# A GNN layer on one core: when x is copied, nine raw groups, PSUM banks of the edge loop, and the order of store and eviction

## The diff under test

The copy of x to the output is issued by ScalarE after the third step of the P split, instead of two steps after the end of the x part of the first stage. NRAW is 9 instead of 8. The messages of all groups use one PSUM bank and the transposed scan another, where each had two in turn, and the waits of TensorE are made one group stricter. The bank that this leaves free holds a copy of the row 1 to 42, which the comparison that builds L now reads from PSUM. In ScalarE's loop the eviction of group s - 1 comes ahead of the store of group s - 2.

```diff
--- before.py
+++ after.py
@@ -49,7 +49,7 @@
     PS = 3
     RS = 4
 
-    NRAW = 8
+    NRAW = 9
     NSTEP = NB + NRAW
     assert NRAW <= RING
 
@@ -136,7 +136,9 @@
 
         bank = [ctx.enter_context(nc.psum_tensor(f"bank{i}", [P, GE], f32)) for i in range(8)]
         hT_ps, q_ps, p_ps, col_ps = bank[0:2], bank[2:4], bank[4:6], bank[6:8]
-        A_ps, M_ps, ST_ps, sel_ps = bank[0:2], bank[2:4], bank[4:6], bank[6:8]
+        A_ps, M_ps, ST_ps, sel_ps = bank[0:2], bank[2], bank[3], bank[6:8]
+
+        iota_free_ps = bank[4][:, 0:WN]
 
         S_ = {n: sem(n) for n in """
             dve_init pool_init ident_ready weights_in wdiff_ready src_in dst_in edges_memset base_in bias_in
@@ -493,8 +495,6 @@
                     q_out(s - 2)
                 if s == 1:
                     small_loads()
-                if s == NB + 2:
-                    copy_x()
 
             for b in range(NB):
                 n, c, k = tiles_of(b), b % PS, b % 2
@@ -503,6 +503,8 @@
                 act.activation(p_part[:, c, 0:n, 0, :], p_ps[k][0:NP, 0:n * F].rearrange("p (t f) -> p t f", f=F), ACT.Copy).then_inc(S_["p_hi"], 1)
                 act.wait_ge(S_["p_sub"], b + 1)
                 act.activation(p_part[:, c, 0:n, 1, :], p_rest[:, k, 0:n, :], ACT.Copy).then_inc(S_["p_mid"], 1)
+                if b == 2:
+                    copy_x()
 
             for half in range(2):
                 act.wait_ge(S_["rel_T"], half + 1)
@@ -520,7 +522,7 @@
                 act.wait_ge(S_["tr_done"], g + 1)
                 wait(act, "sel_done", g - 1)
                 wait(act, "released", g - 1)
-                act.activation(ST[:, g % 2, :, 0:F], ST_ps[g % 2][:, :].rearrange("p (t f) -> p t f", f=F),
+                act.activation(ST[:, g % 2, :, 0:F], ST_ps[:, :].rearrange("p (t f) -> p t f", f=F),
                                ACT.Copy).then_inc(S_["st_evac"], 1)
 
             def store_window(g):
@@ -534,10 +536,10 @@
             for s in range(NG + 2):
                 if s < NG:
                     hidden(s)
+                if 1 <= s <= NG:
+                    evacuate(s - 1)
                 if s >= 2:
                     store_window(s - 2)
-                if 1 <= s <= NG:
-                    evacuate(s - 1)
 
         @block.tensor
         def _(pe):
@@ -615,14 +617,14 @@
 
             def messages(g):
                 pe.wait_ge(S_["h_done"], g + 1)
-                wait(pe, "scan_done", g - 1)
-                pe.matmul(M_ps[g % 2][:, :], w2_sb[:, :], H[:, g % 2, :], start=True, stop=True).then_inc(S_["m_done"], 1)
+                wait(pe, "scan_done", g)
+                pe.matmul(M_ps[:, :], w2_sb[:, :], H[:, g % 2, :], start=True, stop=True).then_inc(S_["m_done"], 1)
 
             def turn(g):
                 pe.wait_ge(S_["scan_done"], g + 1)
-                wait(pe, "st_evac", g - 1)
+                wait(pe, "st_evac", g)
                 for t in range(GT):
-                    i = pe.transpose(ST_ps[g % 2][:, t * P:(t + 1) * P], S[:, g % 2, t * P:(t + 1) * P], ident[:, :])
+                    i = pe.transpose(ST_ps[:, t * P:(t + 1) * P], S[:, g % 2, t * P:(t + 1) * P], ident[:, :])
                 i.then_inc(S_["tr_done"], 1)
 
             def select(g):
@@ -757,6 +759,8 @@
             dve.wait_ge(S_["rel_col_ready"], 2)
             dve.wait_ge(S_["dve_init"], 6)
             dve.wait_ge(S_["bias_in"], 48)
+            dve.tensor_copy(iota_free_ps, iota_free1[:, :]).then_inc(S_["dve_init"], 1)
+            dve.wait_ge(S_["dve_init"], 7)
 
             def one_hot(g):
                 dve.wait_ge(row_in[g % AHEAD], 16 * (g // AHEAD + 1))
@@ -768,7 +772,7 @@
                 r, m = g // GR, (g % GR) * GT
                 wait(dve, "sel_done", g - 1)
                 dve.tensor_tensor(L[:, g % 2, :, :],
-                                  iota_free1[:, :].rearrange("p (o w) -> p o w", o=1).to_broadcast([P, GT, WN]),
+                                  iota_free_ps.rearrange("p (o w) -> p o w", o=1).to_broadcast([P, GT, WN]),
                                   rel_last_col[:, r, m:m + GT].rearrange("p (t o) -> p t o", o=1).to_broadcast([P, GT, WN]),
                                   ALU.is_equal).then_inc(S_["L_done"], 1)
 
@@ -778,7 +782,7 @@
                 wait(dve, "tr_done", g - 1)
                 wait(dve, "scan_done", g)
                 initial = 0.0 if g == 0 else S[:, 1 - k, GE - 1:GE]
-                dve.tensor_tensor_scan(S[:, k, :], rowbuf[:, g % AHEAD, 1, :], M_ps[k][:, :], initial, ALU.add, ALU.max
+                dve.tensor_tensor_scan(S[:, k, :], rowbuf[:, g % AHEAD, 1, :], M_ps[:, :], initial, ALU.add, ALU.max
                                        ).then_inc(S_["scan_done"], 1)
 
             def finish(g):
```

## The computation

```python
def reference(x, src, dst, W1, b1, W2, b2):      # x (6250, 128), 100000 edges, dst sorted
    h = relu(layernorm(x))                       # no scale or shift, eps 1e-5
    feat = concatenate([h[dst], h[src] - h[dst]], axis=-1)
    m = relu(feat @ W1 + b1) @ W2 + b2           # W1 (256, 128), W2 (128, 128)
    out = segment_max(m, dst, num_segments=6250) # 0 where a node has no edge
    return x + out
```

## Baseline

| what | before |
|---|---|
| median of 3 runs | 1024.59 us (1024.03 to 1025.94) |
| profiled execution, its own time | 1024.31 us |
| its span | 1022.5 us |
| TensorE matmul busy | 840.8 us (82%) |
| VectorE busy | 524.5 us (51%) |
| ScalarE busy | 312.8 us (31%) |
| GpSimd busy | 751.6 us (74%) |
| chain that ended last, largest shares | PE 29%, POOL 19%, DMA 17%, ACT 14%, issue 12% |

### Its profile

How to read it: one execution, slowest core, us unless ns; L and a number is a source line. 1 busy time by engine, 2 the same in 40 slices (tenths; PEclk the granted TensorE clock), 3 DMA queues, 4 the chain that set the end, 5 groups by cost and what they waited for, 6 DMA issues and landing times.

```text
span 1022.5 us, 18102 instructions
## 1 busy us (share of the span) xinstructions
PE 840.8 (82%) x4860; PEld 554.4 (54%) x4860; DVE 524.5 (51%) x1278; ACT 312.8 (31%) x528; POOL 751.6 (74%) x791
## 2 busy tenths in 40 slices
PE   4674888888888888888888888888888878788886
PEld 3663555555555555555555555555555545455553
DVE  5874454555555554555555455455444545444453
ACT  4863222223222223222322222222222222222222
POOL 5557777777777777777777777777777777777773
PEclk9985899999999999999999999999999999999999
DMA  9568444444444444444444444445444444434331
GB/s 218 178 213 263 119 132 125 126 133 126 126 132 129 125 129 126 127 132 132 124 128 132 128 124 131 124 129 132 121 117 128 124 116 121 119 114 125 115 87 33
DMA packets 109177, 134.52 MB, mean 132 GB/s; under 512 B 50266, under 2 KB 67492, under 8 KB 108886
## 3 DMA queue, kind: packets, MB, share of 16 engines
q1 hardware_dynamic: 71642, 73.96, 26.0%
q0 software_dynamic: 25024, 51.30, 18.4%
q10 hardware_dynamic: 12408, 8.09, 2.7%
HBM read 120.63 MB, written 15.82 MB: 133 GB/s over the span
## 4 chain that ended last, share of the span: by engine, by line
PE 29%; POOL 19%; DMA 17%; ACT 14%; issue 12%; ACTq 5%; DVE 2%; SPq 0%; POOLq 0%; DVEq 0%
POOL G L305 19%; PE bank L613 14%; PE bank L633 13%; DMA out_dram<-res 12%; ACT ST L523 7%; ACT H L517 6%; ACTq L530 2%; ACTq L527 2%; DMA G<-q_table,idx_all 2%; DMA p_planes<-p_part 2%; DMA end_row<-in_dst_dram 1%; DMA x_sb<-in_x_dram 1%; PE bank L559 1%; PE bank L569 1%; DVE p_rest L751 0%
## 5 line engine op out<-in xcount | busy, mean ns | idle before, releaser
L305 POOL DMA_INDIRECT G<-q_table,idx_all x752 | 722.0, 960 | 241.8 <-issue 236.4
L781 DVE TENSOR_TENSOR_SCAN S<-rowbuf,S,bank 128x512 f32<-128x512 bf16 x195 | 249.6, 1280 | 436.1 <-PE bank L619 436.1
L633 PEld LDWEIGHTS bank<-ST,L 128*42 128x42 f32 x1568 | 160.8, 118 | 245.5 <-ACT ST L523 245.4
L517 ACT ACTIVATE H<-bank,b_col 128x512 f32<-128x512 f32 x196 | 134.8, 688 | 481.4 <-PE bank L613 478.6
L633 PE MATMUL bank<-ST,L 128*42 128x129 f32 x1568 | 212.3, 277 | 82.7 <-ACT ST L523 82.5
L613 PE MATMUL bank<-ident,G 128*128 128x128 f32 x1564 | 228.7, 290 | 26.1 <-DMA G<-q_table,idx_all 25.8
L619 PE MATMUL bank<-H,w_sb 128*128 128x512 f32 x392 | 222.8, 651 | 24.2 <-ACT H L517 0.7
L613 PEld LDWEIGHTS bank<-ident,G 128*128 128x128 f32 x1564 | 191.7, 193 | 67.1 <-DMA G<-q_table,idx_all 37.4
L523 ACT ACTIVATE ST<-bank 128x512 f32<-128x512 f32 x196 | 117.1, 597 | 187.2 <-DMA out_dram<-res 155.5
L625 PE MATMUL bank<-ident,S 128*128 128x128 f32 x784 | 119.0, 275 | 0.0
L619 PEld LDWEIGHTS bank<-H,w_sb 128*128 128x128 f32 x392 | 59.3, 190 | 99.8 <-ACT H L517 99.8
(11 more groups left out here) (72 smaller groups left out, 205.9 us busy)
## 6 DMA issues: line engine op xcount, KB each, us to landing
rowbuf<-rows_dram SPq DMA_DIRECT2D x196, 256.0 KB
G<-q_table,idx_all POOLq DMA_INDIRECT x752
p_win<-p_planes SPq DMA_DIRECT2D x196, 31.5 KB
out_dram<-res ACTq DMA_DIRECT2D x196, 21.0 KB
x_win<-in_x_dram SPq DMA_DIRECT2D x195, 21.0 KB
p_planes<-p_part SPq DMA_DIRECT2D x12, 336.0 KB
out_dram<-in_x_dram ACTq DMA_DIRECT2D x1, 3125.0 KB, 12.0
q_table<-q_rows SPq DMA_DIRECT2D x12, 224.0 KB
```

The lines of the kernel that those rows point to most:

```text
L305: pool.indirect_dma_start(G[:, c, t, :], None, q_table[:, :], idx_of(g * GT + t)).then_inc(signal, 16)
L517: act.activation(H[:, g % 2, :], A_ps[g % 2][:, :], ACT.Relu, bias=b1_col[:, :]).then_inc(S_["h_done"], 1)
L633: i = pe.matmul(sel_ps[g % 2][0:WN, 0:F + 1], L[:, g % 2, t, :], ST[:, g % 2, t, :], start=(t == 0), stop=(t == GT - 1))
L781: dve.tensor_tensor_scan(S[:, k, :], rowbuf[:, g % AHEAD, 1, :], M_ps[k][:, :], initial, ALU.add, ALU.max).then_inc(S_["scan_done"], 1)
```

## Timing with the edit

Run time went down by 0.92%.

The changed kernel takes 1014.74 us (median of 4 runs, 1014.29 to 1015.28) against 1024.31 us for the kernel before in the paired runs (1021.99 to 1025.94). The ratio is 0.9908, 95% interval 0.9888 to 0.9929, which is 9.6 us less. The span of the profiled execution went from 1022.5 to 1012.5 us.

A forecast was written before the change was run, and what follows sets the result against it. GpSimd, issuing the indirect gathers, was taken to set the end. Of 10 us gained the ring left some 5.5; with 1 us from the row in PSUM, less half a microsecond at the last store but one, it predicted 1018 us, range 1012.5 to 1021.5.

The forecast's parts named there:

- GpSimd's gathers set the end, and the loop has time to spare: Whole kernel: GpSimd needs 5.05 us for a group of four gathers, the loop using them turns in 4.45 us.
- the eviction moved up: ScalarE's loop, eviction ahead of the store: worth about 0.4 us a group there and nearly nothing at the end.
- The single banks for messages and scan add no wait: TensorE in the loop: no real wait added, since it already waits for the same scan and eviction earlier.
- The ninth raw group spares 5.05 us of gathers: GpSimd in the q phase: a ninth raw group takes out four gathers, 5.05 us.
- the full ring: GpSimd at group 20's gather, which needs group 0 consumed: a wait of 4.6 us, leaving some 5.5 of 10 us.
- The gathers from q start about 5 us earlier without the copy beside the last stores of q: Start of GpSimd's gathers from q: at about 52.5 instead of 57.48 with the copy of x away, another 5 us.
- The copy delays the loop by 6 us: P split before the loop: the copy shares DMA engines with the stores of P, whose end opens the loop; 6 us.
- the extra raw step: Before the loop: the step added by the ninth raw group delays the P split by 2.1 us.
- The slower outcome that the prediction feared: Stores of P held up 15 us or more, group 0 ends 17 us later, GpSimd stopped: 1028 us; slower, chance 0.04.
- its two gains: Gathers before group 20: 5.05 us from the ninth raw group and another 5 us from the earlier start, together 10 us.
- The row in PSUM may spare 1 us in all: GpSimd's gathers: the iota row in PSUM may spare a few that run over 0.95 us, 1 us in all.
- The last store but one slips by 0.5 us: End of the kernel: the last store but one slips by half a microsecond behind the last eviction.

## Review

### Why the prediction held, and where its steps failed

The main cause of the 9.6 us is the row of L in PSUM. Put into the kernel before, with only the one bank for messages that frees its place, it gave 1016.01 us, ratio 0.9906, against 0.9908 for the whole change. The changed kernel with the row back in SBUF took 1032.97 us, and with the store put back ahead of the eviction in both, 1022.13 us in SBUF against 1014.70 in PSUM. It works through GpSimd: the 703 distances between gathers, from the first of group 20 to the last, took 888.03 us before and 879.09 us after, 8.94 us less.

- **GpSimd's gathers set the end, and the loop has time to spare.** This held. The changed loop turned in 4.00 us where it had taken about 4.5 us (both from 200 to 300 us), and with the store put back ahead of the eviction, which slowed it to 4.56 us, the kernel took 1014.70 us against 1014.74. So the eviction moved up is worth 0.56 us a group to the loop (0.4 was forecast) and nothing at the end.
- **The single banks for messages and scan add no wait.** This held as far as the end shows: the kernel before with one bank for messages and the row in PSUM took 1016.01 us, and its loop turned in about 4.5 us from 200 to 300 us, as before. The single bank of the scan was not tried alone.
- **The ninth raw group spares 5.05 us of gathers.** This failed. With eight raw groups the changed kernel took 1013.24 us, no longer than with nine. The four gathers were spared, and GpSimd spent the time waiting at the full ring: 6.96 us with nine groups, 0.52 us with eight. It failed because of the moved copy, as far as the runs show: with nine groups and the copy at its old place the ring made no wait and the time was 1012.08 us, with eight groups and that place, and the old order and scan banks, 1016.01 us. The ninth group was not tried alone there.
- **The gathers from q start about 5 us earlier without the copy beside the last stores of q.** The start came at 53.33 us instead of 57.48, within 1 us of the 52.5 forecast. It scatters, though: at 53.3 to 56.3 us in the five profiled kernels with the moved copy, at 57.5 to 59.3 in the three with the copy at its old place. It brought nothing, for the same reason.
- **The copy delays the loop by 6 us.** This term was too small. Relu of group 0 began at 117.44 instead of 104.64 us, 12.8 us later. With the copy alone back at its old place it began at 108.59 us and the kernel took 1012.08 us, so the copy delays the loop by 8.85 us: behind it the split of P waited 4.56 and 9.17 us for its stores. The other 3.95 us, from 104.64 to 108.59, came with the ninth group and the rest of the change, where the prediction had 2.1 us for the extra raw step. The full ring was forecast to take back 4.6 us of 10. Of the 9.2 us that the ninth group and the earlier start stand for (5.05 and 4.15) 7.2 were lost again, 6.7 of them at the ring (its 6.96 less the 0.30 that stand before every gather), and group 20 was gathered 1.99 us earlier, not 5.5. The slower outcome that the prediction feared, a ring that takes more than was gained, did not come. The prediction had also read the gather at 118.33 us as the first of group 20, which is the next one, at 119.58; and 118.33 less its two gains is 108.3 us, not 108.1.
- **The row in PSUM may spare 1 us in all.** This is the step of the sum that failed most: it spared 8.94 us. Its price stood in the numbers at hand. The plain distance of two gathers is 1.250 us, the mean the prediction used was 1.264, and 14 ns times 752 gathers are 10.5 us (measured: 12.7 ns times 703, 8.94 us). The prediction named the gathers over 0.95 us but did not multiply. In the loop before, 47 gathers took over 1.05 us; after, 2.
- **The last store but one slips by 0.5 us.** The tail behind the last gather grew by 0.93 us, and went back to 14.92 us with the store put ahead of the eviction again. That the order does this is likely but not clean: the kernel before with the row in PSUM, in the old order, also had 15.59 us.

Two of these errors have opposite signs, 3.5 us too much gain for the gathers up to group 20 and 8 us too little for the row in PSUM. So the forecast of 1018 us came within 3.3 us of the 1014.74 measured by luck, on a wrong route: its terms (5.5 and 1 gained, 0.5 lost) make 6.0 us, 1018.6 from the 1024.59 it began with, and 5.5 of them stood on the copy, the raw group and the ring, where 2 us were found.

What stretches a gather is shown by where L stands. Before, the 50 gathers with an L running 0.2 us after their start took 1.105 us on average. With the row in PSUM the 29 such gathers took 0.941 us. The stretch ends with L: in all 196 cases of the three kernels with the row in SBUF in which L began between 0.15 us before and 0.12 us after the gather, the gather ended 0.817 to 0.826 us after L did. A gather left alone takes 0.945 us, so by an estimate from these figures it has something to do about 0.12 us after its start that waits until L is done. That it is a port of SBUF which both engines need is not measured by any run here. The Trainium skill, page "SBUF — State Buffer", section "Who interferes with whom", says that a VectorE instruction with two inputs in SBUF contends with a GpSimd instruction that reads SBUF. By that rule the gather, which reads its indices from SBUF, is held, and one operand of L in PSUM sets it free; the traces agree, 1.105 against 0.941 us. The same section says that the order of issue decides which of the two blocks; here a gather that began 0.06 us ahead of L was the one that waited (1.20 us) and L kept its 0.32 us, so the start of the gather in the profile is not what decides.

The new order of store and eviction is harmless only beside the row in PSUM. With the row in SBUF the new order took 1032.97 us and the old order 1022.13 us, 10.8 us apart. The faster loop, 4.00 us a group, then met every third gather at its start, and kept step with it because the stretched gather (1.20 us) made three distances just 4.00 us. The slower loop falls into step too, but with every second L, every 8.9 us: up to 400 us 21 gathers took over 1.05 us to 63 L's, against 46 to 70. Of the 9.2 us between the two profiled spans 7.05 lie in the 703 distances, 0.9 ahead of them and 1.2 in the tail.

### What to carry to other kernels

Where a row of many equal instructions sets the end, take its shortest common distance and its mean from the profile, and multiply the difference by the count: 13 ns were 9 us here, and what another engine ran where the long ones began was the cause, mended by one small constant operand in PSUM. Before booking work taken from an engine, see what next stops it: four gathers fewer and a start 4 us earlier both ran into the same full ring, which the moved copy had kept full by delaying its reader.

### What the hardware showed that was not expected

- Only the beginning of a gather is open to this. In the kernel before, an L running 0.5 us after the gather's start left it at 0.945 us on average (73 gathers); running 0.2 us after the start it made it 1.105 us (50 gathers). L itself was never the one that waited: 0.316 to 0.321 us in the loop before. And the stretch is set by L's end, to within 0.01 us: the gather ended 0.82 us behind it, so the later L began, up to 0.12 us into the gather, the longer the gather (1.08 us with L 0.06 us ahead, 1.20 with L 0.06 us behind).
- Two engines without a common semaphore at that point can fall into step through such a stretch. Making the loop faster, 4.00 us instead of 4.5, raised the gathers over 1.05 us from 57 to 72 and the sum of the 703 distances by 7.05 us, and the kernel with the faster consumer took 10.8 us more.
- One copy of 3125 KB, issued at 72.20 us and landed 15.4 us later, held back the stores of P beside it (336 KB and less): two of them made ScalarE wait 4.56 and 9.17 us, where the longest such wait in the kernel before was 1.66 us, and the loop started 8.85 us later than with the copy at 48.03 us.
